# A two-layer attention kernel: part of the prologue's depthwise convolution on TensorE, its grid and logarithms on 128 partitions, its hats on two other engines

## The chip, the cores and the metric

One NeuronCore of a Trainium2 chip runs the whole kernel in one launch. The metric is the device time of that launch in microseconds (us), lower is better. The core has TensorE (matrix products, results in PSUM, which has eight banks of 512 fp32 per partition), VectorE, ScalarE, GpSimd and the queues that issue transfers (DMA), here mostly SyncE's (SP). Each engine works off its own instructions in order; semaphores join them.

## The reference

Input x has 2 images of 256 channels and 32 x 32 pixels. The first layer is a deformable attention block. Its beginning, which this change is about:

```python
xn = _bn(x, bn1_g, bn1_b)
q = _gconv1x1(xn, qw)                                  # 8 groups of 32 channels
off = conv(qg, off_dw_w, stride (4, 4), padding 1, 6 x 6 taps, one filter per channel)
off = gelu(off + off_dw_b)                             # 8 x 8 positions a group
off = tanh(einsum('bchw,oc->bohw', off, off_pw_w)) * 4.0
vx, vy = gx + off[:, 0], gy + off[:, 1]
nx, ny = 2 * vx / 7 - 1, 2 * vy / 7 - 1
kv = _grid_sample(xn, (nx, ny))                        # bilinear, 64 points a group
k, v = _gconv1x1(kv, kw), _gconv1x1(kv, vw)
pos = grid_q - grid_kv
bias = sign(pos) * log1p(abs(pos))
bias = relu(relu(bias @ cpb_w1 + b1) @ cpb_w2 + b2) @ cpb_w3 + b3   # for every pixel and point
attn = softmax(q @ k * scale + bias)
```

Then come the values, an output projection, an MLP of 1024 hidden channels, and a second layer of plain attention over 1024 tokens with 8 heads. All of it is fp32.

## The kernel before

**Prologue.** SP loads x and the weights. ScalarE scales x to XN (L443). TensorE forms q (L825) into all eight PSUM banks; VectorE copies it to qpad, an image with a border (L627). TensorE transposes XN into the banks (L833), ScalarE copies that to xnT (L447), and GpSimd copies q from qpad over XN (L389, q_copied). The depthwise convolution is 36 taps on VectorE: tap 0 is a multiplication (L634), each later one a fused multiply and add into conv (L636) of 128 x 288 elements, read from qpad with a step of four rows and four columns; `link` makes each wait for the one before. ScalarE takes the Gelu (L449), TensorE the pointwise product (L840) into 32 rows (16 groups, two coordinates) of 64 points, ScalarE the Tanh (L451), and four small VectorE operations (L640 to L643) make the grid gxy. SP writes it to DRAM (L266) and reads it back to all 128 partitions (L268) as gb.

**Hats.** Bilinear sampling is a product with hat functions: for each point and pixel, relu(1 - |distance|) in x times the same in y. ScalarE makes each hat by an Abs (L460) and a Relu (L462): one hx for x, eight in wsm for the eight blocks of 128 pixels. The products wsm times hx are made by GpSimd for blocks 0 to 3 (L394, WS_POOL = 4) and by VectorE for 4 to 7 (L675). TensorE multiplies xnT by them, block after block in order (L862, 32 records a block), into bank 1. kvs is copied (L490), then k (L869) goes to bank 2 and v (L873) to bank 3, and ScalarE stores them as ks (L494) and vs (L498).

**Logarithms.** VectorE forms pos on 32 partitions of 2048 elements (L648) and its positive and negative parts (L650, L651); ScalarE takes two logarithms (L453, L455); VectorE subtracts (L658) and splits the result into three bf16 parts (L662 to L667). SP sends them through DRAM to S (L280, L283) and to raw (L286, L276).

**Body.** The bias network runs over 16 groups of 32 chunks. For chunk m, VectorE (even m, L684) or GpSimd with a VectorE relu (odd m, L409 and L690) makes h1; TensorE does the corrections (L883, `offset`) and layer 2 (L892) into z2[m % 3], which are banks 0-1, 2-3 and 4-5; ScalarE takes the relu (L503); TensorE does layer 3 (L901). Before chunk 0 TensorE waits for k_saved and v_saved. Softmax, projection, MLP and the second layer follow.

Of the kernel before, what the change touches and what calls it, by code (L numbers as in the profile page):

```python
# [7 lines left out]
P = 128  # L8
B, C, H, W = 2, 256, 32, 32
N = H * W  # L10
# [5 lines left out]
KD = 8  # L16
# [30 lines left out]
WS_POOL = 4  # L47
# [12 lines left out]
def build(nc, d, out):  # L60
# [5 lines left out]
    with ctx:  # L66
# [12 lines left out]
        s_d = dram("s_d", [3, G, J * W], bf16)  # L79
# [6 lines left out]
        gridj = sb("gridj", [2 * G, J])  # L86
        gridq = sb("gridq", [2 * G, W])
# [14 lines left out]
        off = sb("off", [2 * G, J])  # L102
        vpos = sb("vpos", [2 * G, J])
        npos = sb("npos", [2 * G, J])
        gxy = sb("gxy", [2 * G, J])
# [18 lines left out]

        conv, gel = (big[:, i, 0:T * 9 * KD].rearrange("p (a b) -> p a b", b=KD) for i in (10, 11))
# [10 lines left out]
        pos = BT[0:2 * G, 0:4, :].rearrange("p a b -> p (a b)")  # L136
        pp = BT[0:2 * G, 4:8, :].rearrange("p a b -> p (a b)")
        pn = BT[0:2 * G, 8:12, :].rearrange("p a b -> p (a b)")
        s3 = BT[0:2 * G, 12:16, :].rearrange("p a b -> p (a b)")
# [10 lines left out]
        spt = [qpad[:, :, :].rearrange("p a b -> p (a b)")[0:2 * G, N * a:N * (a + 1)].bitcast(bf16) for a in range(3)]  # L150
# [20 lines left out]
        xT_ready, xT_saved, conv_ready, gelu_ready = (sem(x) for x in ("xT_ready", "xT_saved", "conv_ready", "gelu_ready"))  # L171
# [6 lines left out]
        abs_ready, hat_ready, ws_pool = sem("abs_ready"), sem("hat_ready"), sem("ws_pool")  # L178
# [69 lines left out]
        def _(sp):  # L248
# [17 lines left out]
            sp.dma_start(grid_d, gxy[:, :]).then_inc(grid_out, 16)  # L266
# [4 lines left out]
            sv = s_d.rearrange("a g (m n) -> a m g n", m=8)  # L271
# [14 lines left out]
            sp.dma_start(s_f, s3).then_inc(sf_out, 16)  # L286
# [13 lines left out]

            sp.wait_ge(ws_pool, WS_POOL)
            sp.wait_ge(ws_ready, NK - WS_POOL)
# [69 lines left out]
        def _(pool):  # L372
# [65 lines left out]
        def _(act):  # L438
            act.dma_start(sel, d["sel"]).then_inc(ld_w1, 16)
            act.wait_ge(scales_ready, 1)  # L440
            for t in range(T):
                act.wait_ge(ld_x[t // CT], 16)
                act.activation(XN[:, t, :], X[:, t, :], ACT.Identity, scale=sc[:, t % CT:t % CT + 1],  # L443
                               bias=v("bn1_b", t % CT)).then_inc(xn_ready, 1)
            for r in range(2 * T):
# [5 lines left out]
            act.activation(off[:, :], ps[0:2 * G, 0:J], ACT.Tanh).then_inc(off_ready, 1)  # L451
# [41 lines left out]
            for h in range(HP):  # L493
                act.activation(ks[D * h:D * (h + 1), :, h, :], bank(2)[D * h:D * (h + 1), 0:T * J].rearrange("p (t j) -> p t j", t=T),  # L494
                               ACT.Identity, scale=SCALE).then_inc(k_saved, 1)
            act.wait_ge(v_ready, 1)
            for i in range(2):
                act.activation(vs[J * i:J * (i + 1), :, :, D * i:D * (i + 1)],  # L498
                               bank(3)[J * i:J * (i + 1), :].rearrange("p (t c o) -> p t c o", t=T, c=2)[:, :, :, D * i:D * (i + 1)],
# [94 lines left out]
        def _(dve):  # L594
# [35 lines left out]
            for tap in range(TAPS * TAPS):  # L630
# [6 lines left out]
            dve.sem_inc(conv_ready, 1)  # L637
# [8 lines left out]
            shape = (2 * G, J, W)  # L646
            r3 = "p (j q) -> p j q"
            link(dve.tensor_tensor(pos.rearrange(r3, j=J), gridq[:, :].unsqueeze(1).to_broadcast(shape),  # L648
# [24 lines left out]
            for k in range(WS_POOL, NK):  # L673
# [531 lines left out]
```

## Time and profile before

| | |
|---|---|
| median of 3 runs | 1362.77 us (1358.43, 1362.77, 1364.05) |
| profiled execution | 1364.95 us |
| its span, first to last instruction | 1363.2 us |
| granted TensorE clock, mean | 0.971 |
| busy share: PE, DVE, ACT, POOL | 92%, 59%, 60%, 51% |
| first product of the body (L883) | 92.52 us after the span's start |

### The profile page before, as it was taken

Reading aid. Unit: us, or ns where it says so; the run is one execution under the profiler, and the core shown is the slowest. Engines: PE = TensorE matmul, PEld = TensorE weight load, DVE = VectorE, ACT = ScalarE, POOL = GpSimd, SP = SyncE. Lnnn points to the kernel's source line nnn. Section 1 sums busy time; section 2 is a strip of 40 time slices with the busy share of each in tenths; the row PEclk is TensorE's granted clock in tenths of the full one; section 3 lists DMA queues with packets and bytes.
Section 4 is the critical chain, followed back from the end, with each engine's and each line's share of the span. In section 5 each row is a group of like instructions: output and inputs, shape, how many; then the busy total and the mean of one; then the engine's idle time right before and its main releaser. Section 6 shows DMA issues by size and latency. Waiting matters only on the chain.

```text
span 1363.2 us, 24765 instructions
## 1 busy us (share of the span) xinstructions
PE 1258.7 (92%) x10364; PEld 484.7 (36%) x10364; DVE 807.5 (59%) x954; ACT 815.0 (60%) x899; POOL 694.4 (51%) x363
## 2 busy tenths in 40 slices
PE   4159999999999999999999999879999899999998
PEld 2132222222222222222222223634444644444443
DVE  6876666666666666666666665730002667777773
ACT  3378777777777777777777775442212344555552
POOL 4076666666666666666666663320000055565564
PEclk9579999999999999999999999989999989999999
DMA  2141101110110011011101100000005222222212
GB/s 71 41 148 32 32 1 32 32 32 2 32 32 21 13 32 32 2 32 32 32 1 32 32 1 1 1 0 0 0 0 206 110 49 54 58 57 56 56 33 74
DMA packets 21842, 51.40 MB, mean 38 GB/s; under 512 B 5394, under 2 KB 10258, under 8 KB 21572
## 3 DMA queue, kind: packets, MB, share of 16 engines
q1 hardware_dynamic: 19424, 43.53, 11.9%
q10 hardware_dynamic: 2308, 6.30, 1.8%
q8 instruction: 82, 1.34, 0.4%
q14 instruction: 28, 0.23, 0.1%
HBM read 36.63 MB, written 10.95 MB: 35 GB/s over the span
## 4 chain that ended last, share of the span: by engine, by line
PE 85%; DMA 5%; DVE 4%; POOL 2%; ACT 2%; issue 1%; ACTq 1%; SPq 0%; POOLq 0%; DVEq 0%
PE ps L892 32%; PE ps L901 17%; PE ps L883 5%; PE ps L1055 5%; PE ps L998 4%; PE ps L1008 4%; PE ps L1083 4%; PE ps L1094 4%; DMA h1h<-q_d 3%; DVE big L636 2%; PE ps L1027 2%; DMA qk<-q_d 1%; PE ps L1104 1%; POOL big L394 1%; PE ps L1037 1%; PE ps L985 1%
## 5 line engine op out<-in xcount | busy, mean ns | idle before, releaser
L892 PE MATMUL ps<-big,w 64*64 64x512 f32 x4096 | 483.3, 588 | 0.0
L503 ACT ACTIVATE big<-ps 128x1024 f32<-128x1024 f32 x256 | 262.1, 1024 | 178.7 <-PE ps L892 178.7
L690 DVE TENSOR_SCALAR big<-big 128x1024 f32<-128x1024 f32 x256 | 177.8, 695 | 263.8 <-POOL big L409 263.8
L684 DVE TENSOR_TENSOR big<-qpad,ps 128x1024 f32<-128x1024 f32 x256 | 311.1, 1215 | 7.9 <-ACT ps L482 5.4
L409 POOL TENSOR_TENSOR big<-qpad 128x1024 f32<-128x1024 f32 x128 | 244.7, 1911 | 133.1 <-PE ps L892 69.4
L409 POOL TENSOR_TENSOR big<-qpad,V 128x1024 f32<-128x1024 f32 x128 | 244.5, 1910 | 129.6 <-PE ps L892 73.4
L503 ACT ACTIVATE big<-ps,vec 128x1024 f32<-128x1024 f32 x256 | 284.1, 1110 | 0.0
L901 PE MATMUL ps<-big,w3s 128*32 128x512 f32 x2048 | 246.2, 598 | 1.3 <-ACT big L503 1.3
L892 PEld LDWEIGHTS ps<-big,w 64*64 64x64 f32 x4096 | 146.5, 133 | 205.9 <-issue 112.6
L588 ACT ACTIVATE big<-ps 128x1024 f32<-128x1024 f32 x128 | 131.1, 1024 | 117.3 <-PE ps L1083 117.2
L434 POOL TENSOR_TENSOR big<-big 128x1024 f32<-128x1024 f32 x32 | 76.1, 2378 | 232.0 <-ACT big L588 232.0
L760 DVE TENSOR_REDUCE amax<-ps 128x1 f32<-128x1024 f32 x128 | 156.4, 1222 | 59.7 <-PE ps L1055 56.0
L901 PEld LDWEIGHTS ps<-big,w3s 128*32 128x32 f32 x2048 | 53.4, 109 | 181.8 <-ACT big L503 92.2
L434 POOL TENSOR_TENSOR BT<-big 128x1024 f32<-128x1024 f32 x32 | 76.3, 2383 | 59.5 <-ACT big L588 49.6
L883 PE MATMUL ps<-S,wl 57*64 57x512 bf16 x1024 | 102.1, 389 | 1.5 <-ACT vs L498 1.5
L1094 PE MATMUL ps<-big 128*32 128x256 f32 x1024 | 82.9, 397 | 0.0
L883 PEld LDWEIGHTS ps<-S,wl 57*64 57x64 bf16 x1024 | 29.5, 105 | 144.7 <-ACT big L503 80.7
L1055 PE MATMUL ps<-h1l,h1h 96*128 96x512 f32 x176 | 67.0, 463 | 10.9 <-DMA h1h<-q_d 9.1
L752 DVE SCALAR_TENSOR_TENSOR X<-ps,vec,X 128x512 f32<-128x512 f32 x8 | 6.0, 751 | 105.0 <-PE ps L1008 105.0
L544 ACT ACTIVATE big<-ps,vec 128x512 f32<-128x512 f32 x32 | 22.0, 689 | 73.0 <-PE ps L998 73.0
L1083 PE MATMUL ps<-h1h,h1l 98*128 98x512 f32 x176 | 57.2, 406 | 0.4 <-DVE amax L760 0.4
L998 PE MATMUL ps<-XN,m 128*128 128x512 f32 x128 | 55.7, 593 | 0.8 <-DVE X L743 0.8
(146 smaller groups left out, 988.4 us busy)
## 6 DMA issues: line engine op xcount, KB each, us to landing
raw<-s_f SPq DMA_DIRECT2D x32, 512.0 KB, 6.2
h1l<-k_d SPq DMA_DIRECT2D x33, 128.0 KB, 3.6
h1h<-q_d ACTq DMA_DIRECT2D x33, 128.0 KB, 4.1
X<-in_x SPq DMA_DIRECT2D x2, 1024.0 KB, 6.1
q_d<-XN SPq DMA_DIRECT2D x4, 512.0 KB, 3.6
k_d<-XN SPq DMA_DIRECT2D x4, 512.0 KB, 4.1
q_d<-big SPq DMA_DIRECT2D x4, 512.0 KB, 4.0
k_d<-big SPq DMA_DIRECT2D x4, 512.0 KB, 5.3
```

The lines of the kernel that those rows point to most:

```text
L409: pool.tensor_tensor(h1[m % HRING].rearrange("p (y a b) -> p y a b", y=2, b=W), u.unsqueeze(2).to_broadcast(shape), a[:, :, HALF // W * hf ...
L434: pool.tensor_tensor(PSUMS[j % 2], PT[2 * j % PRING], PT[(2 * j + 1) % PRING], ALU.add).then_inc(added, 1)
L503: act.activation(h2[m % H2RING], z2[m % ZRING], ACT.Relu, bias=v("cb2") if m % 2 else 0.0).then_inc(h2_ready, 1)
L588: act.activation(PT[s % PRING], bank(2 * across_pair(s), 2), ACT.Exp).then_inc(pr_ready, 1)
L684: dve.tensor_tensor(h1[m % HRING].rearrange("p (y a b) -> p y a b", y=2, b=W), u.unsqueeze(2).to_broadcast(shape), b[:, :, HALF // W * hf: ...
L690: dve.tensor_scalar(h1[m % HRING], h1[m % HRING], 0.0, None, ALU.max).then_inc(h1_ready, 1)
L760: dve.tensor_reduce(amax[n % HEADS3][:, it:it + 1], bank(2 * along_pair(x), 2), AX.X, ALU.max, negate=True).then_inc(mx_ready, 1)
L883: pe.matmul(z2[m % ZRING][CH * y:CH * (y + 1), HALF * x:HALF * (x + 1)], wl1[CH * x:CH * x + KROWS, 2 * w + y, :], S[CH * x:CH * x + KROWS ...
L892: last = pe.matmul(z2[m % ZRING][CH * y:CH * (y + 1), HALF * x:HALF * (x + 1)], w2[CH * x:CH * (x + 1), :], h1[m % HRING][CH * x:CH * (x + ...
L901: last = pe.matmul(zb[32 * k:32 * (k + 1), :], w3s[:, a:a + 32], h2[(m + k // 2) % H2RING][:, HALF * (k % 2):HALF * (k % 2 + 1)], start=(m ...
L1055: last = pe.matmul(bank(2 * along_pair(x) + hf), QS[n % HEADS3][0:ROWS, P * it:P * (it + 1)], KS[n % HEADS3][0:ROWS, HALF * hf:HALF * (hf ...
L1094: last = pe.matmul(bank(6 + n % 2)[D * c:D * (c + 1), 0:QUARTER], V[:, n, kt, :], PT[s % PRING][:, QUARTER * c:QUARTER * (c + 1)], start=( ...
```

## The change

- **Taps.** Taps 14 to 35 (PE_TAPS = 22) go to TensorE, as products of a diagonal 128 x 128 matrix of the tap's weights with the same stepped view of qpad, accumulated in bank 0. ScalarE makes the 22 diagonals from the identity (into big, rows 4 to 6), between XN and the copies of the transposes. VectorE does taps 0 to 13 and adds bank 0.
- **128 partitions.** The pointwise product is done in four parts of 16 points, each on another 32 rows. Tanh, grid, pos, logarithms and the three parts have 128 partitions with 16 points (512 elements) each, instead of 32 with 64 (2048). gridj, gridq and the transfers to grid_d, s_f and s_d change shape with them.
- **Hats.** GpSimd makes no product. VectorE makes all eight. For blocks 1, 4 and 6 (SHORT) ScalarE does the Abs only, and VectorE does min(a, 1) * hx and then hx minus that.
- **k and v** go to banks 4 and 5, and TensorE waits for their copies at chunk 2 instead of chunk 0.

```diff
+PE_TAPS = 22
+SHORT = (1, 4, 6)
+QJ = J // 4
...
+        diag = big[:, 4:7, :].rearrange("p a b -> p (a b)")[:, 0:PE_TAPS * P].rearrange("p (i n) -> p i n", n=P)
...
-            sp.dma_start(grid_d, gxy[:, :]).then_inc(grid_out, 16)
+            sp.dma_start(grid_d.rearrange("r (k c) -> k r c", k=4), gxy[:, :]).then_inc(grid_out, 16)
...
-                sp.dma_start(s_d[a], spt[a][G:2 * G, :]).then_inc(s_out[a], 16)
+                sp.dma_start(s_d[a].rearrange("r (k n) -> k r n", k=4), spt[a]).then_inc(s_out[a], 16)
...
-            for k in range(WS_POOL):
-                pool.wait_ge(hat_ready, k + 2)
-                pool.tensor_tensor(wsm[:, k, :], wsm[:, k, :], hx[:, :], ALU.mult).then_inc(ws_pool, 1)
...
+            for i in range(PE_TAPS):
+                act.activation(diag[:, i, :], ident[:, :], ACT.Identity, scale=v("dw_w", TAPS * TAPS - PE_TAPS + i)).then_inc(diag_ready, 1)
...
-                act.activation(dst, src, ACT.Abs, scale=-1.0, bias=pixel).then_inc(abs_ready, 1)
-                act.wait_ge(abs_ready, i + 1)
-                act.activation(dst, dst, ACT.Relu, scale=-1.0, bias=1.0).then_inc(hat_ready, 1)
+                if i - 1 in SHORT:
+                    act.activation(dst, src, ACT.Abs, scale=-1.0, bias=pixel).then_inc(hat_ready, 1)
+                else:
+                    act.activation(dst, src, ACT.Abs, scale=-1.0, bias=pixel).then_inc(abs_ready, 1)
+                    act.wait_ge(abs_ready, i + 1 - sum(1 for k in SHORT if k < i))
+                    act.activation(dst, dst, ACT.Relu, scale=-1.0, bias=1.0).then_inc(hat_ready, 1)
...
-            for tap in range(TAPS * TAPS):
+            for tap in range(TAPS * TAPS - PE_TAPS):
...
-            dve.sem_inc(conv_ready, 1)
+            dve.wait_ge(taps_ready, 1)
+            dve.tensor_tensor(conv[:, :, :], conv[:, :, :], bank(0)[:, 0:T * 9 * KD].rearrange("p (a b) -> p a b", b=KD), ALU.add).then_inc(conv_ready, 1)
...
-            for k in range(WS_POOL, NK):
+            for k in range(NK):
                 dve.wait_ge(hat_ready, k + 2)
-                dve.tensor_tensor(wsm[:, k, :], wsm[:, k, :], hx[:, :], ALU.mult).then_inc(ws_ready, 1)
+                if k in SHORT:
+                    dve.scalar_tensor_tensor(wsm[:, k, :], wsm[:, k, :], 1.0, hx[:, :], ALU.min, ALU.mult).then_inc(short_ready, 1)
+                    dve.wait_ge(short_ready, SHORT.index(k) + 1)
+                    dve.tensor_tensor(wsm[:, k, :], hx[:, :], wsm[:, k, :], ALU.subtract).then_inc(ws_ready, 1)
+                else:
+                    dve.tensor_tensor(wsm[:, k, :], wsm[:, k, :], hx[:, :], ALU.mult).then_inc(ws_ready, 1)
...
+            pe.wait_ge(diag_ready, PE_TAPS)
+            pe.wait_ge(xT_saved, 1)
+            for i in range(PE_TAPS):
+                ky, kx = divmod(TAPS * TAPS - PE_TAPS + i, TAPS)
+                last = pe.matmul(bank(0)[:, 0:T * 9 * KD].rearrange("p (a b) -> p a b", b=KD), diag[:, i, :],
+                                 qpad[:, ky:ky + STRIDE * (T * 9 - 1) + 1:STRIDE, kx:kx + STRIDE * (KD - 1) + 1:STRIDE],
+                                 start=(i == 0), stop=(i == PE_TAPS - 1))
+            last.then_inc(taps_ready, 1)
...
-            for t in range(T):
-                last = pe.matmul(ps[0:2 * G, 0:J], pwl[:, t, :, :].rearrange("p c g -> p (c g)"), gel[:, 9 * t:9 * t + KD, :],
-                                 start=(t == 0), stop=(t == T - 1))
+            for k in range(4):
+                for t in range(T):
+                    last = pe.matmul(bank(1)[2 * G * k:2 * G * (k + 1), 0:QJ], pwl[:, t, :, :].rearrange("p c g -> p (c g)"),
+                                     gel[:, 9 * t + 2 * k:9 * t + 2 * (k + 1), :], start=(t == 0), stop=(t == T - 1), skip_group_check=True)
...
-            pe.wait_ge(k_saved, HP)
-            pe.wait_ge(v_saved, 2)
             for m in range(PAIRS * G + AHEADQ):
                 if m < PAIRS * G:
+                    if m == ZRING - 1:
+                        pe.wait_ge(k_saved, HP)
+                        pe.wait_ge(v_saved, 2)
```

## Rows read from the trace of the kernel before

**Rows 1.** The page: busy us by engine, share of the span, instructions.

```profile
PE 1258.7 (92%) x10364; PEld 484.7 (36%) x10364; DVE 807.5 (59%) x954; ACT 815.0 (60%) x899; POOL 694.4 (51%) x363
```

**Rows 2.** Chain of waits in order of time: start us, us, what.

```profile
23.40 0.50 DVE big L634
...
35.48 0.73 DVE big L636
...
52.22 0.73 DVE big L636
53.03 0.54 ACT big L449
53.62 1.08 PE ps L840 x8
55.91 2.70 DMA grid_d<-gxy
58.63 4.65 DMA m<-grid_d
63.30 1.16 ACT m L460
...
67.74 16.04 POOL big L394 x4
83.83 3.50 PE ps L862 x144
...
88.41 0.39 ACT kvs L490
...
92.52 0.41 PE ps L883 x4
```

**Rows 3.** Timeline of the prologue: start us, us, engine, line, operation.

```profile
9.83 4.64 ACT L443 ACTIVATE XN<-X,vec,sc 128x1024 f32<-128x1024 f32 x4 [2.25 <-DVE sc L604]
...
12.76 9.87 PE L825 MATMUL ps<-XN,outw 128*128 128x512 f32 x16 [1.83 <-DMA vw<-in_vwT]
...
22.47 3.66 PE L833 MATMUL ps<-ident,XN 128*128 128x128 f32 x32
...
65.44 1.13 ACT L460 ACTIVATE big<-m,vec 128x1024 f32<-128x1024 f32 x1
...
67.57 1.13 ACT L460 ACTIVATE big<-m,vec 128x1024 f32<-128x1024 f32 x1
...
80.91 0.58 SPq L283 DMA_DIRECT2D S<-s_d  x1
...
89.88 1.09 PE L873 MATMUL ps<-vw,kvs 128*64 128x128 f32 x16
```

**Rows 4.** Timeline of TensorE's weight loads in L825: start, us, [idle before].

```profile
17.19 0.34 PEld L825 LDWEIGHTS ps<-XN,outw 128*128 128x128 f32 x1 [0.52 <-issue]
...
19.47 0.19 PEld L825 LDWEIGHTS ps<-XN,outw 128*128 128x128 f32 x1 [0.24 <-issue]
```

**Rows 5.** Groups by line and shape: busy us, mean ns; idle before.

```profile
L734 DVE SCALAR_TENSOR_TENSOR big<-ps,vec,smax 128x512 f32<-128x512 f32 x16 | 12.0, 751 | 0.4 <-issue 0.4
...
L782 DVE TENSOR_TENSOR big<-ps,big 128x256 f32<-128x256 f32 x16 | 6.7, 417 | 0.1
...
L791 DVE SCALAR_TENSOR_TENSOR XN<-ps,vec,XN 128x1024 fp32r<-128x1024 f32 x4 | 5.1, 1284 | 11.0 <-ACT XN L560 11.0
...
L658 DVE TENSOR_TENSOR BT<-BT 32x2048 f32<-32x2048 f32 x1 | 2.3, 2280 | 2.2 <-ACT BT L455 2.2
...
L579 ACT ACTIVATE big<-ps 128x256 f32<-128x256 f32 x16 | 6.1, 382 | 17.2 <-PE ps L1037 17.2
```

**Rows 6.** Stretches: length, busy us (x instructions) of each engine, granted clock, DMA.

```profile
28.00:29.00 1.00, 0.00 (x0) 0.00 (x0) 1.00 (x1) 0.44 (x1) 1.00 (x2) 0.78 0.00 0
...
71.00:72.50 1.50, 1.08 (x32) 0.84 (x32) 1.47 (x2) 1.50 (x2) 1.50 (x2) 0.50 1.03 213
...
86.00:87.00 1.00, 1.00 (x64) 1.00 (x60) 0.00 (x0) 0.00 (x0) 0.00 (x0) 0.71 0.00 0
```

More of the change, by code:

```diff
@@ L78, in build @@
         s_f = dram("s_f", [2 * G, J * W], fp32)
[L79 removed]
+        s_d = dram("s_d", [3, 2 * G, J * W], bf16)
         q_d = dram("q_d", [2, G * D, N], fp32)
@@ L85, in build @@
         ident = sb("ident", [P, P])
-        gridj = sb("gridj", [2 * G, J])
-        gridq = sb("gridq", [2 * G, W])
+        gridj = sb("gridj", [P, QJ])
+        gridq = sb("gridq", [P, W])
         X = sb("X", [P, T, N])
@@ L101, in build @@
         pwl = sb("pwl", [P, T, 2, G])
[L102 to L105, printed above, removed]
+        off = sb("off", [P, QJ])
+        vpos = sb("vpos", [P, QJ])
+        npos = sb("npos", [P, QJ])
+        gxy = sb("gxy", [P, QJ])
         w1s = sb("w1s", [2, CH])
@@ L133, in build @@
         smax, ssum, srec = ([sb(f"{n}{i}", [P, NK]) for i in range(2)] for n in ("smax", "ssum", "srec"))
[L136 to L139, printed above, removed]
+        pos, pp, pn, s3 = (BT[:, i, :] for i in range(4))
         xnT = big[:, 0:4, :]
@@ L148, in build @@
         hm = big[:, 6:10, :].rearrange("p a b -> p (a b)").rearrange("p (f n) -> p f n", f=FT)
-        spt = [qpad[:, :, :].rearrange("p a b -> p (a b)")[0:2 * G, N * a:N * (a + 1)].bitcast(bf16) for a in range(3)]
+        spt = [qpad[:, :, :].rearrange("p a b -> p (a b)")[:, N // 4 * a:N // 4 * (a + 1)].bitcast(bf16) for a in range(3)]
         ps = ctx.enter_context(nc.psum_tensor("ps", [P, 8 * 512], fp32))
@@ L170, in build @@
         scales_ready, xn_ready, q_ready, q_saved = (sem(x) for x in ("scales_ready", "xn_ready", "q_ready", "q_saved"))
-        xT_ready, xT_saved, conv_ready, gelu_ready = (sem(x) for x in ("xT_ready", "xT_saved", "conv_ready", "gelu_ready"))
+        xT_ready, xT_saved, diag_ready, taps_ready, conv_ready, gelu_ready = (
+            sem(x) for x in ("xT_ready", "xT_saved", "diag_ready", "taps_ready", "conv_ready", "gelu_ready"))
         pwl_ready, pw_ready, off_ready, gxy_ready = (sem(x) for x in ("pwl_ready", "pw_ready", "off_ready", "gxy_ready"))
@@ L285, in _ @@
             sp.wait_ge(sf_ready, 1)
-            sp.dma_start(s_f, s3).then_inc(sf_out, 16)
+            sp.dma_start(s_f.rearrange("r (k n) -> k r n", k=4), s3).then_inc(sf_out, 16)
             send(0)
@@ L299, in _ @@
                     send(a + 1)
-            sp.wait_ge(ws_pool, WS_POOL)
-            sp.wait_ge(ws_ready, NK - WS_POOL)
+            sp.wait_ge(ws_ready, NK)
             sp.wait_ge(q_copied, T)
@@ L450, in _ @@
             act.wait_ge(pw_ready, 1)
-            act.activation(off[:, :], ps[0:2 * G, 0:J], ACT.Tanh).then_inc(off_ready, 1)
+            act.activation(off[:, :], bank(1)[:, 0:QJ], ACT.Tanh).then_inc(off_ready, 1)
             act.wait_ge(pn_ready, 1)
@@ L644, in _ @@
             dve.sem_inc(gxy_ready, 1)
-            shape = (2 * G, J, W)
+            shape = (P, QJ, W)
             r3 = "p (j q) -> p j q"
-            link(dve.tensor_tensor(pos.rearrange(r3, j=J), gridq[:, :].unsqueeze(1).to_broadcast(shape),
+            link(dve.tensor_tensor(pos.rearrange(r3, j=QJ), gridq[:, :].unsqueeze(1).to_broadcast(shape),
                                    npos[:, :].unsqueeze(2).to_broadcast(shape), ALU.subtract))
@@ L868, in _ @@
             for t in range(T):
-                last = pe.matmul(bank(2)[:, J * t:J * (t + 1)], kw[:, t % CT, :], kvs[:, t, :], start=True, stop=True)
+                last = pe.matmul(bank(4)[:, J * t:J * (t + 1)], kw[:, t % CT, :], kvs[:, t, :], start=True, stop=True)
             last.then_inc(k_ready, 1)
@@ L872, in _ @@
                 for i in range(2):
-                    last = pe.matmul(bank(3)[J * i:J * (i + 1), P * t:P * (t + 1)], kvs[:, t, :], vw[:, t % CT, :],
+                    last = pe.matmul(bank(5)[J * i:J * (i + 1), P * t:P * (t + 1)], kvs[:, t, :], vw[:, t % CT, :],
                                      start=True, stop=True)
@@ L1189 @@
         "x": a["x"].reshape(B, C, N), "vecs": vecs, "ident": _np.eye(P, dtype=_np.float32),
-        "gridj": _np.concatenate([_np.tile(j % KD, (G, 1)), _np.tile(j // KD, (G, 1))]).astype(_np.float32),
-        "gridq": _np.tile(gq, (2 * G, 1)),
+        "gridj": _np.stack([_np.stack([j % KD, j // KD])[r // G, QJ * k:QJ * (k + 1)] for k in range(4) for r in range(2 * G)]).astype(_np.float32),
+        "gridq": _np.tile(gq, (P, 1)),
         "qwT": a[L0 + "qw"].transpose(0, 2, 1), "kwT": a[L0 + "kw"].transpose(0, 2, 1), "vwT": a[L0 + "vw"].transpose(0, 2, 1),
```

14 lines of the change are left out of this document (5 added, 9 removed).

## The prediction

> **What bounds the kernel now.** I read the page first, then the chain of waits from the start, then the timeline of the same stretch. By the page TensorE is busy 92% of the span [rows 1]: the body is a TensorE stream, and the diff does not touch it. What it touches lies before that stream: the body's first product (L883) starts at 92.52 us [rows 2]. So the question is by how much 92.52 moves.
>
> The chain shows what sets that time. VectorE works alone through the taps, from 23.40 to the end of the last at 52.22 + 0.73 = 52.95, and the Gelu starts at 53.03. Then come the pointwise product, Tanh, four small VectorE operations and the issue of the grid's transfer at 55.91 (2.88 us after the Gelu's start); two transfers in series, 2.70 and 4.65 us; the first hat at 63.30; then not the hats but GpSimd, four products in 16.04 us from 67.74, 4.0 us each; TensorE takes the samples in order, is held back by them, and works off the last five of eight from 83.83; kvs is copied at 88.41, k and v are formed and stored, and at 92.52 the body begins [rows 2]. Nothing of all this overlaps the body, so what the chain loses here the whole time loses.
>
> **The taps.** Removed: taps 14 to 35 on VectorE. Tap 13 (the thirteenth of L636) starts at 35.48 and takes 0.73 [rows 2], so VectorE is done at 36.2; GpSimd's copies of XN come in the same place as before and slow the same early taps.
>
> Added: 22 diagonal products of 288 columns. TensorE's transposes run 3.66 us from 22.47 [rows 3], so it is free at 26.13, and all of qpad is written by then, since the last transposes wait for it. In the product for q a record of 512 columns follows the other by 0.19 + 0.24 = 0.43 us [rows 4], and eight products make 16 records [rows 3], so a product of full precision costs two records. For 288 columns: 2 x 0.427 x 288/512 = 0.48 us; 22 make 10.6, and the taps end at 36.7. Their weights load in 0.19 [rows 4], under a record of 0.24.
>
> What no row shows is TensorE reading with a step: each tap takes every fourth element, eight in a row. The nearest rows are VectorE's. The first tap, a multiplication, takes 0.50 us, a later one, which also reads conv, 0.73 [rows 2]. Unstepped, a fused operation takes 1.284 us for 1024 elements and 0.751 for 512 [rows 5], so 1.04 ns per element and 0.22 fixed. Per element that leaves (0.73 - 0.22)/288 = 1.77 ns for a later tap and (0.50 - 0.22)/288 = 0.97 for the first. Bounds for a tap on TensorE: 0.48 (the step costs nothing) and 2 x 288 x 1.77 ns = 1.02 (each record paced like VectorE's later taps). I take 0.48: on the first tap the step alone slowed nothing, and a record of TensorE asks for an element only each 0.43/512 = 0.83 ns.
>
> The Trainium skill speaks against this edit (SBUF — State Buffer, the note on SBUF cachelines among the port tables): accesses that stay in a 16-byte line run at full bandwidth, and each one that goes to a new line pays. A tap steps by 16 bytes, so every element would pay. By that rule the sum would have a price near the upper one in place of 0.48; by the first tap's row it would not. Rival 1 is this.
>
> The diagonals: 22 copies of 128x128 on ScalarE, after its four passes over X, which start at 9.83 and take 4.64 [rows 3], so from 14.5. A copy of 128x256 takes 0.38 [rows 5]; at no more than that, 22 end at 22.9, before TensorE wants them at 26.13. Cost nothing, hidden behind the product for q and the transposes; without that cover up to 8.4. The wider gridj and gridq lie in SP's queue ahead of the weights whose landing lets TensorE begin at 12.76 [rows 3]; the count of issues is the same, so nothing, 0.3 at most.
>
> VectorE then adds the PSUM sum: 256 elements of the like take 0.417 [rows 5], so 0.45. Gelu at 36.7 + 0.05 + 0.45 + 0.06 = 37.26 instead of 53.03: **gain 15.8** (at the upper price per tap: end at 48.6, gain 3.9).
>
> **From Gelu to the grid.** Before 2.88, with the pointwise product's 8 records in 1.08 us [rows 2]. It becomes 32 records of 16 columns, each with a weight load. The kv products show 32 records in 1.08 us at granted clock 0.50, spread over four column strips [rows 6]; here four products in succession share a strip. I take 1.5, between 1.0 and 2.1. **Loss 0.4.** Tanh and the rest keep their count and have fewer elements; taken as the same.
>
> The first transfer now writes 64-byte pieces from 128 partitions; the second is unchanged. Behind it in SP's queue, much earlier than before, stand the transfer of s_f and the first part of s, because VectorE and ScalarE have 512 elements a partition instead of 2048 (one subtraction alone took 2.28 us [rows 5]). **Loss 0.3**, from 0 to 1.5. ScalarE's two logarithms end before the grid lands: the grid is ready near 40.6, pos and its parts need about 1.1 more, the logarithms some 1.3, so 43, against a landing near 48. The hats therefore start on the landing: 37.26 + 3.3 + 2.7 + 4.65 + 0.3 = 48.2 (before 63.30). S is no new wait: its last placing was issued at 80.91 [rows 3], and with 2.70 to land, as the grid's first transfer took, it was 9 us ahead of 92.52; it moves up by these 15, the body by about 22, and its own steps shorten.
>
> **The hats.** Before, from 63.30 to the copy of kvs at 88.41: 25.1 [rows 2]. After, ScalarE: a pair of Abs and Relu takes 2.13 (65.44 to 67.57), a lone Abs at most its 1.13, overlapping the next by a little [rows 3]; I take 1.0. Six pairs and three lone Abs: 12.8 + 3.0 = 15.8. VectorE: a product of 2048 elements takes 2.28 [rows 5], so one of 1024 unhindered 1.2; a short hat costs a fused 1.25 more. Blocks 0 to 3 have their hats at 4.3, 5.3, 7.4 and 9.5 after the start; VectorE has done its first three blocks at 4.3 + 1.2 + 2.45 + 1.2 = 9.2, then works without a pause through 3 to 7: 9.5 + 1.2 + 2.45 + 1.2 + 2.45 + 1.2 = 18.0. TensorE's last 32 records add 1.08 [rows 6]: 19.1. **Gain 6.0.** Were the fused operation as slow as in the taps (0.22 + 1024 x 1.77 ns = 2.0), three of them would add 2.4 and leave 3.6. ScalarE's first sums and bounds follow its last hat and lie behind VectorE's tail and TensorE's.
>
> **k and v in other banks.** TensorE no longer waits for ks and vs before the first two chunks. The products for v end 1.09 after 89.88, at 90.97 [rows 3], and the body begins there instead of at 92.52: **gain 1.5**. ScalarE stores both before chunk 2 wants them. A part comes back where the first odd chunks, made by GpSimd and VectorE in turn, are not there as early: **loss 0.4**, from 0 to 1.5.
>
> **The clock.** Before, it was granted 0.50 in the kv stretch and rose within the microsecond from 86 (0.71), after TensorE had worked solidly from 83.83 [rows 2, 6]; so the body began at the upper level. It now begins after a shorter solid stretch. **Loss 0.6**, from 0 to 3.
>
> **Sum.** 15.8 - 0.4 - 0.3 + 6.0 + 1.5 - 0.4 - 0.6 = 21.6. The profiled execution took 1364.95 (its span 1363.2 and 1.75 around it), so 1343.4 after; it lies 2.2 above the median of the runs. On the median: 1362.8 - 21.6 = 1341.2, and I say 1341.5. Chance 0.65.
>
> **Rival 1, the step costs on TensorE** (0.13): at 1.02 per tap the gain shrinks by 11.9: 1353; halfway 1347. For it speaks the 0.73 of a later VectorE tap, against it the 0.50 of the first [rows 2].
>
> **Rival 2, the clock falls within the taps** (0.11): it was 0.78 over the microsecond from 28 [rows 6], so it fell little over 2 us after the last transpose. Products run there now. Should it fall all the same, a tap costs 0.96 until it rises. At the start, records of the product for q still followed each other by 0.34 + 0.52 = 0.86 at 17.19, and by 0.43 at 19.47, having begun at 12.76 [rows 3, 4]: some 6 us at half pace, so 3 us lost: 1344.5. All taps at 0.96: 10.6 lost, 1352.
>
> **Rival 3, VectorE's fused operations bound the hats** (0.07): 2.0 us each, as above: 1344.
>
> **Rival 4, no gain or slower** (0.04): TensorE's stepped reading is far worse than VectorE's. All the rest saves 5.8, so the change costs from the point where the Gelu starts later than 53.03 + 5.8, which is taps ending at 58.3: 32.1/22 = 1.46 us each, three times my price and 1.4 times the upper bound. At 1.8 us each it would be 1370. No row reads so slowly.
>
> **How the numbers follow.** At the least, with none of the small losses and hats 0.5 shorter, 23.8 are gained: 1339; the runs lie some 3 around their middle, so 1336. Upwards, 1352 takes in rivals 2 and 3 and the milder part of rival 1. Range 1336 to 1352; the forecast's own 1337 to 1346. A measurement of this kernel tells 0.5%, 6.8 us, from no change. Faster by more: the forecast, rivals 2 and 3 and nearly all of rival 1, 0.92. Within it 0.04, slower 0.04, from rival 4 and the worst of rival 1.
>
> **What would show it.** Of the changed kernel: tap products from 26.1 with records 0.24 apart, ending near 36.7; Gelu near 37.3; first hat near 48.2; VectorE without a pause through blocks 3 to 7 and TensorE's last sample record near 67.3; the body's first product near 70.0, and everything after it as far from that as before. It is wrong if tap records follow by much more than 0.24, if the fused operation takes 2 us, if the grid's transfers grow by microseconds, or if the body, for which nothing in the diff gives a cause, changes its pace.

## The result, and the profile after

| | before | after |
|---|---|---|
| median | 1361.74 us (14 runs, 1357.19 to 1368.53) | 1357.03 us (14 runs, 1349.57 to 1360.37) |
| profiled execution, its span | 1364.95, 1363.2 | 1349.57, 1347.7 |
| granted TensorE clock, mean | 0.971 | 0.986 |

After to before is 0.9958 by ratio, interval 0.994 to 0.9976: a gain of 5.7 us (4.7 between the medians) where 21.6 were predicted. The profiled execution is the lowest of its 14, so two more were profiled (below). The ratios leave out executions over 1.5% above the fastest of their kernel, one each of e_best and p_15.

The chain of waits from the start (start us, us, what) answers to [rows 2]:

```profile
25.75 22.60 PE ps L847 x44
...
48.45 0.46 DVE big L639
...
48.93 0.54 ACT big L447
...
49.52 0.90 PE ps L857 x32
...
51.54 2.07 DMA grid_d<-gxy
53.63 4.63 DMA m<-grid_d
...
58.28 1.16 ACT m L461
...
67.97 1.23 DVE big L682
...
76.31 1.13 PE ps L876 x32
77.46 0.39 ACT kvs L491
...
77.90 1.97 PE ps L883 x8
79.87 1.91 PE ps L887 x16
81.78 0.57 PE ps L897 x4
```

One piece is new: 44 records of TensorE's taps stand in it for 22.60 us, where the prediction had 10.6. From there everything is late. The products for k and v take 1.97 and 1.91, where those of v took 1.09 [rows 3]. The timeline of the same stretch shows the taps' weight loads (their idle time in brackets) and who waited:

```profile
14.19 6.52 ACT L442 ACTIVATE big<-ident,vec 128x128 f32<-128x128 f32 x22
...
23.54 12.30 DVE L637 SCALAR_TENSOR_TENSOR big<-qpad,vec,big 128x288 f32<-128x288 f32 x13
...
30.18 0.21 PEld L847 LDWEIGHTS ps<-qpad,big 128*128 128x128 f32 x1 [0.30 <-issue]
...
48.45 0.45 DVE L639 TENSOR_TENSOR big<-big,ps 128x288 f32<-128x288 f32 x1 [12.60 <-PE ps L847]
...
62.75 1.22 DVE L682 TENSOR_TENSOR big<-big,m 128x1024 f32<-128x1024 f32 x1 [5.38 <-ACT big L463]
...
63.89 1.22 DVE L678 SCALAR_TENSOR_TENSOR big<-big,m 128x1024 f32<-128x1024 f32 x1
```

A record each 0.21 + 0.30 = 0.51 us, evenly from first to last; VectorE is done at 35.84 and then idle for 12.60. The stretches (length, busy us by engine PE, PEld, DVE, ACT, POOL, granted clock, DMA) tell whether the clock is behind it:

```profile
25.75:36.00 10.25, 10.25 (x21) 4.15 (x21) 9.74 (x11) 2.28 (x4) 4.93 (x4) 1.00 0.01 2
36.00:42.00 6.00, 6.00 (x14) 2.34 (x13) 0.00 (x0) 0.00 (x0) 0.00 (x0) 1.00 0.00 0
42.00:48.30 6.30, 6.30 (x13) 2.28 (x11) 0.00 (x0) 0.00 (x0) 0.00 (x0) 1.00 0.00 0
...
64.00:77.40 13.40, 8.83 (x256) 6.90 (x256) 11.69 (x10) 12.14 (x13) 0.00 (x0) 0.50 0.54 125
77.40:81.70 4.30, 3.80 (x24) 3.36 (x24) 3.04 (x3) 1.89 (x5) 3.38 (x2) 0.50 0.12 40
81.70:88.00 6.30, 6.30 (x62) 2.04 (x60) 3.68 (x4) 5.37 (x7) 3.27 (x3) 0.94 1.04 371
```

It is not: 1.00 through the taps, beside VectorE and GpSimd and without them alike. But it is 0.50 in the sample products, k and v; it was 0.71 in the microsecond from 86 before [rows 6]. The body's L897 by itself:

```profile
L897 PE MATMUL ps<-S,wl x1024: 377/389/632, 81.7 to 827.0; 57*64 57x512 bf16 x171
```

Its first product starts at 81.7, its last at 827.0: 745.3 us, as 744.9 before (92.5 to 837.4).

In this table of eight profiled executions, all read the same way, "behind" is from the start of the body's last L883 or L897 product to the start of the last output product of the second layer.

| | Gelu | first hat | kvs | body's first | body's last | behind |
|---|---|---|---|---|---|---|
| before | 53.0 | 63.3 | 88.4 | 92.5 | 837.4 | 521.9 |
| r_before | 52.3 | 63.1 | 85.8 | 89.9 | 834.8 | 522.2 |
| after | 48.9 | 58.3 | 77.5 | 81.7 | 827.0 | 516.8 |
| r_after | 49.7 | 60.7 | 79.9 | 84.1 | 830.5 | 521.1 |
| r_after2 | 49.0 | 60.5 | 79.7 | 83.9 | 829.8 | 524.0 |
| e_flat | 36.7 | 46.6 | 65.8 | 70.1 | 815.7 | 525.9 |
| e_15 | 40.9 | 51.3 | 70.5 | 74.8 | 820.9 | 517.4 |
| e_gather | 39.4 | 51.1 | 70.3 | 74.5 | 819.6 | 515.6 |

So the body begins 6 to 11 us earlier, not 22.5, and the stretch behind it varies by some us.

### The profile page after: what moved, and what is told of

It is laid out like the page before. It is cut to its first block, busy times and chain, and to the rows that moved or that the text cites. A ratio compares the mean times of both kernels' runs of the same rounds, so it can differ in the third digit from the quotient of the medians.

```text
span 1347.7 us, 24903 instructions
## 1 busy us (share of the span) xinstructions
PE 1277.0 (95%) x10432; PEld 491.8 (36%) x10432; DVE 782.2 (58%) x940; ACT 815.6 (61%) x918; POOL 678.2 (50%) x359
## 4 chain that ended last, share of the span: by engine, by line
PE 87%; DMA 5%; DVE 2%; ACT 2%; issue 1%; ACTq 1%; POOL 1%; SPq 0%; POOLq 0%; DVEq 0%
PE ps L906 33%; PE ps L915 18%; PE ps L897 5%; PE ps L1070 5%; PE ps L1013 4%; PE ps L1023 4%; PE ps L1098 4%; PE ps L1109 4%; DMA h1h<-q_d 3%; PE ps L847 2%; PE ps L1042 2%; DMA qk<-q_d 1%; PE ps L1119 1%; PE ps L1000 1%; PE ps L1158 1%; PE ps L1052 1%
## 5 line engine op out<-in xcount | busy, mean ns | idle before, releaser
L897 PE MATMUL ps<-S,wl 57*64 57x512 bf16 x1024 | 102.3, 390 | 0.0
L897 PEld LDWEIGHTS ps<-S,wl 57*64 57x64 bf16 x1024 | 29.4, 105 | 143.4 <-ACT big L504 80.8
L1070 PE MATMUL ps<-h1l,h1h 96*128 96x512 f32 x176 | 65.2, 451 | 10.6 <-DMA h1h<-q_d 8.8
```

Source lines behind the costliest of these rows:

```text
L897: pe.matmul(z2[m % ZRING][CH * y:CH * (y + 1), HALF * x:HALF * (x + 1)], wl1[CH * x:CH * x + KROWS, 2 * w + y, :], S[CH * x:CH * x + KROWS ...
L1070: last = pe.matmul(bank(2 * along_pair(x) + hf), QS[n % HEADS3][0:ROWS, P * it:P * (it + 1)], KS[n % HEADS3][0:ROWS, HALF * hf:HALF * (hf ...
```

## The experiments

The main question is whether the step in qpad sets the tap's price on TensorE; the rivals are a fixed cost of the small products, a cost of the shared reads of qpad, and the clock. Each ratio is to the kernel before, timed in the same rounds (its interval in brackets). Where two kernels were not timed together, their ratios are compared, as the median of the kernel before itself moved between 1361.7 and 1363.4.

**r_after**: the changed kernel again, no edit.

> The changed kernel as it is, to see how much of its time lies before the body's first product and how much behind it. Theory A (a run-to-run part behind the body): the first product of the body starts again within 0.5 us of 81.7, and what differs from the first profile (span 1347.7) lies in the second layer, where the granted clock dips by chance; the ratio is about 0.996. Theory B (the prologue itself varies): the body's start moves by some microseconds with the run. If nothing is given back behind the body, the ratio should be 1 - 10.8/1362 = 0.992; at 0.996 some 5 us of the 10.8 are given back somewhere.

Measured: 1356.99, ratio 0.9958 (0.9942 to 0.9974). Its profile has the same 0.51 per tap record, and the grid's transfers at 2.99 and 5.31, where the first profile had 2.07 and 4.63; the body begins at 84.1 instead of 81.7. So the prologue itself varies, and theory A was wrong on it.

**r_before**: the kernel before again, one execution, no edit.

> The kernel before as it is, for a second profile. Theory A: the body starts within 0.5 us of 92.5 and the span differs from 1363.2 by some microseconds, all of them in the second layer, where the granted clock dipped between 1060 and 1140 in the first profile. Theory B: the body starts elsewhere.

Measured: 1362.64. GpSimd's four products took 14.09 us instead of 16.04, and the body began at 89.9 instead of 92.5: that much lies between two executions of one kernel. What was predicted against 92.5 was predicted against the slower of the two.

**e_flat**: the taps on TensorE read neighbouring elements; all else is kept.

```diff
-  qpad[:, ky:ky + STRIDE * (T * 9 - 1) + 1:STRIDE, kx:kx + STRIDE * (KD - 1) + 1:STRIDE],
+  qpad[:, :, :].rearrange("p a b -> p (a b)")[:, PADW * ky + kx:PADW * ky + kx + T * 9 * KD].rearrange("p (a b) -> p a b", b=KD),
```

> The 22 products on TensorE read 288 elements that lie side by side in qpad instead of every fourth one of every fourth row, so the taps' sum is of other data (the offsets differ); all else is the changed kernel. Theory A (the step of 16 bytes sets the 0.51 us of a record): records 0.24 us apart, taps end near 36.4 instead of 48.4, the body starts near 69.7, span 12 us shorter than that of the changed kernel, ratio to the kernel before about 0.987. Theory B (the record is held by the 128-column weight loads, by the clock or by VectorE and GpSimd reading qpad at the same time): records stay at 0.51 and nothing moves.

Measured: 1346.01, ratio 0.9882 (0.9859 to 0.9904). Its chain of waits:

```profile
25.43 10.69 PE ps L847 x44
...
36.22 0.47 DVE big L639
36.71 0.54 ACT big L447
...
70.12 0.57 PE ps L897 x4
```

44 records in 10.69 us, 0.243 each; the same count, weights, engines beside it and bank. Only the step went, and 11.9 us with it. The step sets the price: this is shown. The Gelu, predicted for 37.3, starts at 36.7, the body, predicted for 70.0, at 70.1. The second match is partly luck: kvs is copied at 65.8, 1.5 us before the predicted 67.3, and k and v at the lower clock take about as much back. The time is still 4.5 us above the forecast: that part lies behind the body's first product, where the stretch behind the body alone is 4 us longer than before.

**e_15**, and **e_15b**, the same kernel again: seven taps go back to VectorE.

```diff
-PE_TAPS = 22
+PE_TAPS = 15
```

> PE_TAPS = 15 instead of 22, so VectorE does 21 taps. With 1.027 us a tap on TensorE from 25.75 and 0.76 on VectorE, both end at 41.2: the Gelu starts near 41.9 instead of 48.9, the body near 74.7, 7.0 us earlier. Rival (whatever is gained before the body is given back behind it, as the small gain of the whole suggests): the body starts 7 us earlier and the median does not move against the changed kernel.

> The 15-tap kernel once more, beside the changed kernel on one chip. Theory T1 (15 taps save the 7 us by which the body starts sooner and no more): the difference of the two is about 7. Theory T4 (22 taps cost something else as well, since delaying the 15-tap kernel by nine operations gave 1351.1 and not 1357): the difference is about 12 again.

Measured: 1344.15, ratio 0.987 (0.9849 to 0.9891), and 1345.77, ratio 0.9872 (0.9847 to 0.9897). TensorE's 30 records take 15.56 us and end at 40.29, VectorE's last tap at 40.32. The body begins at 74.8, some 9 earlier than in r_after. The ratio is 0.0088 below that of the changed kernel in the same rounds, both times: 12.0 us, which is more than the 9.3 and 7.8 by which the body starts sooner.

**e_15_late**: e_15 with nine more operations of a tap's form on VectorE, so that it begins the body as late as the changed kernel; what they write is written over.

```diff
+            for i in range(9):
+                link(dve.scalar_tensor_tensor(gel[:, :, :], src, v("dw_w", i), conv[:, :, :], ALU.mult, ALU.add))
```

> The kernel with 15 taps on TensorE and nine more VectorE operations of a tap's form after the taps, into a tile that is overwritten later: the result is unchanged, the body starts about 6.8 us later, where it does with 22 taps. Theory T1 (the median follows the body's start, the rest is one length for all): 1344 + 6.8 = 1351, about 6 below the changed kernel's 1357, whose median then holds something that 22 taps cause. Theory T2 (what lies behind the body depends on when it starts, by the state of the clock): about 1357, as the changed kernel. Theory T3 (the 15-tap kernel's 1344 was a lucky set): above 1351 as well, with the body start 6.8 later.

Measured: 1351.11, ratio 0.9936 (0.9914 to 0.9959), Gelu at 49.3, body at 82.7. Its ratio is 0.0066 above that of e_15, 9.0 us (7.0 between the medians), for a body that starts 7.9 later. Against the changed kernel, whose prologue is as long, it is 5.9 faster by the medians but only 3.0 by the ratios, 0.9936 and 0.9958, whose intervals overlap. So a part of what e_15 gained beyond its prologue seems to come from the program and not from when the body starts; this run alone does not show it.

**e_gather**: qpad keeps each row in four runs, every fourth column side by side (the copies into it and out of it do the sorting), so that a tap reads eight elements in a row; 19 taps on TensorE.

```diff
-PADW, PADR = W + 2, 36
+PADW, PADR = 36, 36
...
-PE_TAPS = 22
+PE_TAPS = 19
...
+        def tap_view(ky, kx):
+            c = 9 * ((kx - 1) % 4) + (kx - 1) // 4
+            return qpad[:, ky:ky + STRIDE * (T * 9 - 1) + 1:STRIDE, c:c + KD]
...
-                dve.tensor_copy(qpad[:, row:row + H // 2, 1:1 + W], bank(r).rearrange("p (a b) -> p a b", b=W)).then_inc(q_saved, 1)
+                dve.tensor_copy(qpad[:, row:row + H // 2, :].rearrange("p a (s j) -> p a j s", s=4)[:, :, 0:8, :],
+                                bank(r).rearrange("p (a j s) -> p a j s", j=8, s=4)).then_inc(q_saved, 1)
```

> qpad holds each image row as four runs of every fourth column, so a tap reads eight elements side by side (and still every fourth row), on both engines; VectorE writes q there with the step instead. PE_TAPS = 19. Theory A (the step between single elements is what costs): records 0.24 to 0.25 us, a VectorE tap about 0.52 in place of 0.74, the Gelu near 35.9, the body's first product near 68.5 against 81.7 of the changed kernel, ratio to the kernel before about 0.984. Rival (the jump after eight elements costs too, or the stepped writes into qpad hold up the start): records above 0.3 us or the transposes over 3 us later, and a body start above 74.

Measured: 1342.47, ratio 0.9871 (0.9846 to 0.9895). The timeline:

```profile
23.67 0.37 DVE L641 TENSOR_SCALAR big<-qpad,vec 128x288 f32<-128x288 f32 x1
24.07 14.82 DVE L643 SCALAR_TENSOR_TENSOR big<-qpad,vec,big 128x288 f32<-128x288 f32 x16
...
25.38 9.87 PE L853 MATMUL ps<-qpad,big 128*128 128x288 f32 x38
25.69 8.07 POOL L394 COPY XN<-qpad 128x1024 f32<-128x1024 f32 x4 [12.03 <-PE ps L846]
```

Eight elements in a row are enough for TensorE: 9.87 / 38 = 0.26 us a record. VectorE's first tap (L641) takes 0.37 where it took 0.49 with the step. Its later taps fall from 0.73 to 0.52 once GpSimd has ended, and take up to 2.1 us while it works; GpSimd's sorting copies last 8.07 where the copies lasted 4.93, so VectorE becomes the last. The Gelu starts at 39.4 and the body at 74.5, where 35.9 and 68.5 were expected.

**e_kv**: the kernel before, with only k and v in other banks and the wait at chunk 2.

```diff
-                last = pe.matmul(bank(2)[:, J * t:J * (t + 1)], kw[:, t % CT, :], kvs[:, t, :], start=True, stop=True)
+                last = pe.matmul(bank(4)[:, J * t:J * (t + 1)], kw[:, t % CT, :], kvs[:, t, :], start=True, stop=True)
...
-                    last = pe.matmul(bank(3)[J * i:J * (i + 1), P * t:P * (t + 1)], kvs[:, t, :], vw[:, t % CT, :],
+                    last = pe.matmul(bank(5)[J * i:J * (i + 1), P * t:P * (t + 1)], kvs[:, t, :], vw[:, t % CT, :],
...
-            pe.wait_ge(k_saved, HP)
-            pe.wait_ge(v_saved, 2)
...
+                    if m == ZRING - 1:
+                        pe.wait_ge(k_saved, HP)
+                        pe.wait_ge(v_saved, 2)
```

> The kernel before with only k and v moved to banks 4 and 5 and the wait moved to chunk 2. My prediction's step: body's first product 1.5 us sooner after the copy of kvs (2.6 instead of 4.1 us), nothing else, ratio 0.999. Rival (the clock takes it): the two products before the body run at the lower clock as in the changed kernel (3.9 us instead of 2.1) and the body starts no sooner; here the solid work before them is as it was, so this rival expects them at 2.1 and the 1.5 to show.

Measured: 1361.01, ratio 1.0008 (0.9986 to 1.0029). From the copy of kvs to the body's first product 2.5 us instead of 4.1, with the clock up (k 1.10, v 1.09): the wait is gone. From that copy to the body's last product it is 748.2 instead of 749.0, because the first odd chunks were late, as the chain of waits shows:

```profile
82.45 4.54 PE ps L862 x160
87.05 1.93 POOL big L409
89.00 0.70 DVE big L690
89.78 1.93 POOL big L409
```

So it is worth 0.8 us in the profile, which the measured ratio can't tell from nothing.

**e_hats**: the kernel before, with only the hats of the changed one (VectorE makes all eight products, SHORT hats).

```diff
-            for k in range(WS_POOL):
-                pool.wait_ge(hat_ready, k + 2)
-                pool.tensor_tensor(wsm[:, k, :], wsm[:, k, :], hx[:, :], ALU.mult).then_inc(ws_pool, 1)
...
+                if k in SHORT:
+                    dve.scalar_tensor_tensor(wsm[:, k, :], wsm[:, k, :], 1.0, hx[:, :], ALU.min, ALU.mult).then_inc(short_ready, 1)
+                    dve.wait_ge(short_ready, SHORT.index(k) + 1)
+                    dve.tensor_tensor(wsm[:, k, :], hx[:, :], wsm[:, k, :], ALU.subtract).then_inc(ws_ready, 1)
```

> The kernel before with only the hats changed: GpSimd makes no product, VectorE all eight, three of them without ScalarE's Relu. My prediction's step: from the first hat to the copy of kvs 19.1 us instead of 25.1 or 22.5 (two profiles of the kernel before). VectorE still works on the parts of the logarithms on 32 partitions until about 73 (about 9 us of work without GpSimd beside it), so some of the gain is lost here: kvs near 84 to 85, body near 88. Rival (the samples before the body then come closer together and the clock stays low): k and v take 3.9 us, body near 89 to 90, no gain against the kernel before.

Measured: 1364.28, ratio 1.0015 (0.9996 to 1.0035). First hat 62.6, kvs 85.9, body 91.2: 23.3 us from hat to kvs, not 19.1. Its chain shows two things: VectorE still had the logarithms' parts of 2048 elements a partition before it, so its first product came at 71.89; and TensorE is at the lower clock in k and v.

```profile
62.15 2.29 DVE BT L657
...
71.89 1.13 DVE big L679
...
85.94 0.39 ACT kvs L489
86.38 1.97 PE ps L870 x8
88.35 1.93 PE ps L874 x16
...
91.86 3.04 PE ps L893 x14
```

k and v take 3.9 instead of 2.2, and the first products of layer 2 are slow too; from kvs to the body's last product it is 751.8, the longest of all. The hats alone give nothing: they need the short logarithms, and their own way of feeding TensorE costs clock.

**e_warm**: e_15 with two products of 256 columns into an unused bank behind each of the sample blocks 0 to 5.

```diff
+                if k < NK - 2:
+                    for i in range(2):
+                        pe.matmul(zb[:, 0:256], ident[:, :], XN[:, 0, 256 * i:256 * (i + 1)], start=True, stop=True)
```

> The 15-tap kernel with idle work for TensorE in the hats: after each of the sample blocks 0 to 5 two more products of 256 columns into bank 7, which nothing reads before the body overwrites it; the result is unchanged. Theory A (the body starts at the lower clock because the sample blocks, about 1.1 us of work in every 1.9, do not raise it): the clock rises among the blocks, k and v take 2.2 us instead of 3.9, the body starts near 73 instead of 74.8 and its first chunks run at the upper clock, some 3 us saved in all: about 1341 against 1344. Rival (filler in the way of the sample blocks): kvs later than 70.5 by more than the clock gives back, body at 75 or later.

Measured: 1351.65, ratio 0.9899 (0.9867 to 0.9931). The stretches:

```profile
60.00:62.00 2.00, 2.00 (x35) 1.18 (x33) 1.53 (x3) 1.97 (x3) 0.00 (x0) 0.50 0.95 180
62.00:64.00 2.00, 2.00 (x45) 1.46 (x38) 2.00 (x2) 2.00 (x2) 0.00 (x0) 1.00 0.56 101
64.00:70.00 6.00, 6.00 (x132) 4.20 (x135) 5.93 (x6) 5.93 (x8) 0.00 (x0) 1.00 0.19 60
```

With TensorE busy without a gap the clock is 1.00 from 62 on, k and v take 1.10 and 1.09, and from kvs to the body's last product it is 748.2 instead of 750.4 in e_15. The clock's part is shown: some 2 us. Yet the kernel is slower than e_15, its stretch behind the body 528.1 instead of 517.4. Of these 10.7 us, 6.3 lie between the body's last correction product and the first of the transfers described next, 269.5 us instead of 263.2; there the granted clock is at the lower level for 23.9 us instead of 10.2, and half of the difference, an estimate, is 6.8.

**e_best**: e_gather with 23 taps on TensorE and the filler of e_warm.

> The kernel with the gathered qpad, PE_TAPS = 23 and the filler of e_warm. In the gathered kernel VectorE's 16 taps ended last, at 38.9, beside GpSimd's copies, and TensorE's 19 at 35.2; with 23 both end near 37.2, 1.7 us sooner; with the filler some 3 us more: body near 71, about 1338 against 1342.5. If VectorE's taps beside GpSimd's copies cost as much as they did alone (0.93 mean), 13 taps end at 36.2 and TensorE's 23 at 37.4; if TensorE's records slow down with the copies, later.

Measured: 1347.74, ratio 0.9885 (0.9857 to 0.9913), where 1338 was expected; body at 69.2, the earliest of all, and behind it 524.7. In the second layer's loop over the heads each head's queries are read back from DRAM, and these transfers tell where the time goes. From its chain of waits, and then from that of e_15b:

```profile
1095.16 4.72 DMA h1h<-q_d
1111.38 5.88 DMA qk<-q_d
1128.77 5.44 DMA h1h<-q_d
1145.73 5.41 DMA h1h<-q_d
```

```profile
1103.59 4.83 DMA h1h<-q_d
1119.91 4.93 DMA qk<-q_d
1136.34 4.83 DMA h1h<-q_d
```

A head whose queries land in about 4.8 us takes 16.3 us, one where they need about 5.5 takes 17.1. The same code, the same sizes; which heads are slow differs by kernel. From the first to the last of the 13 reads in the loop it is 203.3 us here, 196.2 in e_15b: that is all of the difference behind the body.

**r_after2**: the changed kernel once more, for its heads.

> The changed kernel once more. Its first profile was of the fastest of 14 runs (1349.6; body at 81.7), the second of a usual one (1357.4; body at 84.2, the first transfers of the grid 1.6 longer). Theory A (the usual body start is near 84, as the transfers vary): a third profile has it at 83.5 to 84.5. Theory B (the usual start is 81.7 and the rest lies in the clock behind the body): 81.7 and a longer second layer.

Measured: 1358.44, ratio 0.996 (0.994 to 0.9981); the body begins at 83.9, as in r_after. The last two heads are slow and the others quick, as in the two profiles before it:

```profile
1257.62 4.84 DMA h1h<-q_d
1273.95 5.79 DMA qk<-q_d
1294.29 5.55 DMA h1h<-q_d
```

**p_15, p_after, p_best**: e_15, the changed kernel and e_best with 20, 34 and 30 small products into an unused bank ahead of the body, where TensorE waits for the grid anyway. They change the number of TensorE's instructions and little else, as nothing waits for them. The edit of p_15 (34 in p_after, 30 in p_best):

```diff
+            for i in range(20):
+                pe.matmul(zb[0:32, 0:16], ident[:, 0:32], ident[:, 0:16], start=True, stop=True)
```

> The 15-tap kernel with 20 tiny products (40 records) in TensorE's idle time before the hats, which nothing reads: 10458 product records instead of 10418, as many as the kernel called e_best here, nothing else. Theory I (the place in TensorE's instruction stream decides where the heads of the second layer fall into the slow pace): the body starts as before near 75.5, and from the third head or so the queries' transfers land in 5.5 us and the heads take 17.1 instead of 16.3, some 6 to 7 us in all: about 1351. Rival (chance, or the clock): no head changes, about 1345.

> The changed kernel with 34 tiny products (68 records) in the same place: 10500 records instead of 10432. Theory I: with more records the slow heads come earlier, about one head for three records (last two at 10432, last five at 10442, all but the first two at 10458, only the first one or two at 10364), so at 10500 they should be past and all heads take 16.3: the last two heads, 17.3 and 18.6 to 20.1 in three of four profiles, save some 3 to 4 us: about 1353 against 1357. Rival: as the changed kernel, 1357.

> The kernel with gathered qpad, 23 taps and filler (median 1347.7, eleven slow heads at 10458 records) with 30 tiny products more (60 records), 10518 in all. Theory I: no slow head, some 8 us less: about 1340, the fastest of all here. Rival: 1347.7 as it was.

| TensorE records | kernels | slow heads | behind the body |
|---|---|---|---|
| 10364 | before, r_before, e_kv, e_hats | the first two, the first, the second, none | 517.2 to 522.2 |
| 10418, 10426 | e_15, e_15b, e_15_late; e_gather | none | 515.6 to 519.6 |
| 10432 | after, r_after, r_after2, e_flat | the last two | 516.8 to 525.9 |
| 10442 | e_warm | the last five | 528.1 |
| 10458 | e_best, p_15 | all but one from the third, all but one from the fourth | 524.7, 524.2 |
| 10500, 10518 | p_after, p_best | none | 519.3, 517.5 |

Measured: p_15 1362.33 (ratio 0.9985, 0.9957 to 1.0014), p_after 1353.47 (0.9924, 0.9907 to 0.9941), p_best 1337.43 (0.9798, 0.9777 to 0.9819). The order came out as expected: products that compute nothing cost e_15 time, 0.0115 of ratio or 15.7 us, and gave p_after and p_best 4.6 and 11.9 us by the ratios (3.5 and 10.3 between the medians). e_best and p_15, quite different in their prologue, have the same count and nearly the same run of slow heads. So the number of TensorE's instructions ahead moves the run of slow heads, which is shown; why it does is not, and it does not fix them alone, for at 10364 four profiles had four patterns, two of them of one kernel.

p_15 missed in size: 1351 was expected. Its profiled execution is 6.7 above that of e_15 by span, as its nine slow heads would give, but it was the lowest of twelve that reach to 1371.31. The mean granted clock of each execution tells of the rest: 0.982 to 0.984 in the three shortest, 0.969 to 0.976 in the nine of 1359.92 and more. An estimate: at 0.976 instead of 0.984 TensorE is at the lower level for some 22 us more, half of which is lost, 11 us, and those executions took 9 to 11 us more. Where in those executions the clock was low no profile shows. In the profiles that there are the clock falls within this loop only right behind a slow head, in before, r_before, e_kv, r_after, r_after2 and e_flat. This stretch of r_after stands right behind a transfer that starts at 1274.7 and takes 5.76:

```profile
1280.00:1285.00 5.00, 4.48 (x24) 2.25 (x28) 2.45 (x2) 1.39 (x2) 1.15 (x1) 0.69 0.07 20
```

No fall stands there in a profile without slow heads. But after, e_warm, e_best and p_15 have slow heads and no fall, so a slow head does not always bring one.

## Why the prediction was wrong

The step that failed is the price of a tap on TensorE. It was put at 0.48 us, between bounds of 0.48 and 1.02, and measured 22.60 / 22 = 1.03, so 12 of the 15.8 us were not there. The upper bound, built from VectorE's later taps at 1.77 ns per element, met it almost exactly: 1.03 / 576 = 1.78 ns. Why two engines come to the same figure no run tests; it may be chance. Rival 1 was the right one, given 0.13.

The choice between the bounds was made by VectorE's first tap, 0.50 us, from which the prediction read that "the step alone slowed nothing": 0.97 ns per element, less than the 1.04 of an unstepped fused operation. But the first tap is a plain multiplication, and its own price without the step was not known. e_gather shows it: the same multiplication on runs of eight elements takes 0.37 us (0.37 in e_best and p_best too). So the step costs the first tap 0.12 us, a later tap 0.21 (0.73 against 0.52) and a record of TensorE 0.25 (0.51 against 0.26). None of them is spared. The slip was to take the unstepped price of one operation as that of another.

The Trainium skill (SBUF — State Buffer, the note on SBUF cachelines) says that accesses which go to a new 16-byte line each time pay. The trace agrees: 0.51 us a record with a step of 16 bytes, 0.24 without, 0.26 with runs of eight elements. By it the sum would have been near 1353; the median was 1357.0. Of the 4 us between them, k and v and the clock (below) are 1.0 to 2.1 and the slower profile of before 1.3.

Point by point, on the profiled execution after:

- **Gelu to the grid's transfer.** Predicted 3.3, measured 48.93 to 51.54 = 2.61: the 32 small products took 0.90 and not 1.5. 0.7 less than predicted.
- **The grid's transfers.** Predicted 7.65, measured 6.74 here, 8.34 and 8.9 in the other two executions of the kernel, whose first hats start at 60.7 and 60.5. Before they took 7.39 and, in r_before, 7.88. On average that is a loss of 0.4, close to the predicted 0.3, but it is smaller than what lies between two executions.
- **Hats.** Predicted 19.1 from the first hat to kvs, measured 58.28 to 77.46 = 19.2; the fused operation took 1.22 against 1.25. Rival 3 is refuted. The gain of 6.0 holds against the 25.1 of the first profile before; in r_before this stretch took 22.8, so it is 3.6 to 6.0.
- **k and v, the ring, the clock.** Predicted a net gain of 0.5 (1.5 - 0.4 - 0.6). From kvs to the body's last product it was 749.0 before and 749.5, 750.6 and 750.1 after: a loss of 0.5 to 1.6. The wait went (e_kv), the ring took back 0.8 of 1.6, and the clock took 2 (e_warm): 0.50 through k, v and the first chunk, because the samples now come in blocks of 1.1 or 2.2 us with pauses, where TensorE had worked off 144 records in one go [rows 2]. I had 0.6 of a possible 3.
- **Rival 2, the clock in the taps**: refuted, 1.00 throughout. **Rival 4**: refuted, with 1.03 where 1.46 was needed.
- **Diagonals.** 22 in 6.52 us, ending at 20.71, hidden as predicted.
- **The body.** 745.3 us, and 746.4 and 745.9 in the other two profiles, against 744.9 twice before: its pace is unchanged, but for its start at the lower clock. What lies behind it was held to be the same: 516.8, 521.1 and 524.0 against 521.9 and 522.2. On average nothing is lost there, but other heads are slow, the last two in every profile of the changed kernel, one or both of the first two before.

At the body's start the three profiles of after stand 8.0 us ahead of the two of before on average (83.2 against 91.2), where 22.5 were predicted: the taps are 12.0 of the missing 14.5, k and v at the lower clock 1.7, and 1.3 is that the first profile of before was the slower, less the 0.7 won ahead of the grid's transfers. The first profile of after is the fastest of its 14; the other two are 7.2 ahead at the body's start and 5.4 in their span, close to the measured 5.7. With the taps at 0.24 a record (e_flat) the prologue came out at the predicted time, and the kernel at 1346.0, in the forecast's range.

## What to carry to other kernels

Moving a strided read to a faster engine does not rid it of its price: lay the data out so that the inner run has several elements, or split the work by the measured price (here 15 taps on TensorE and 21 on VectorE were 12 us faster than 22 and 14, 8 to 9 of it in the prologue). To read a cost of an access pattern from a row, compare the same operation with and without it; where no row has both, give both ends of the bound a real chance, or measure one instruction. After an edit to a long program compare the stretches it does not touch as well: a few instructions more or less moved a far-off stage by up to 8 us in the profiles here.

## What the runs showed of the hardware

- TensorE reading fp32 with a step of 16 bytes: 0.51 us for 288 columns at granted clock 1.00; runs of eight elements 0.26; side by side 0.24. VectorE's fused operation with the step and with the runs: 0.73 and 0.52; its multiplication by a scalar: 0.49 and 0.37.
- Eight sample blocks of 1.1 us, spread over 13.4 us, left the granted clock at 0.50 to their end and beyond; with the pauses filled it was 1.00 from the third block on.
- Transfers of one size in one loop landed in 4.8 or 5.5 us, and which did moved with the number of instructions that TensorE had ahead of them.
- Slow heads do not explain all of the spread: the three profiles of the changed kernel, each with the last two heads slow, had 516.8, 521.1 and 524.0 us behind the body. Their mean granted clock was 0.986, 0.982 and 0.981. Within the loop over the heads the clock fell only right behind slow heads, not at all, once and twice in these three; why it falls at some and not at others stays open.
